# An attention and mixture-of-experts kernel: address loads, padding, table, scatters, identity and shift rows moved in its order

**Profile.** How to read it: one execution, slowest core, us unless ns; L and a number is a source line. 1 busy time by engine, 2 the same in 40 slices (tenths; PEclk the granted TensorE clock), 3 DMA queues, 4 the chain that set the end, 5 groups by cost and what they waited for, 6 DMA issues and landing times.

```text
span 762.0 us, 16201 instructions
## 1 busy us (share of the span) xinstructions
PE 676.5 (89%) x5614; PEld 431.7 (57%) x5614; DVE 556.9 (73%) x1501; ACT 441.2 (58%) x927; POOL 296.7 (39%) x391
## 2 busy tenths in 40 slices
PE   4899999799999999999999999999999886999910
PEld 2555545355554455555455655554558785999910
DVE  5788888578998888899888799987243663444436
ACT  3007677466767676676766676758545442555506
POOL 7001233112122861312574122158214472776555
PEclk9558999989999999999999999999999998999965
DMA  3415204511330442332154143001616675977144
GB/s 101 81 25 79 85 3 68 77 27 26 75 99 3 87 107 35 49 70 81 23 107 86 17 84 86 1 21 39 202 51 189 211 222 174 352 240 233 49 157 175
DMA packets 56351, 74.20 MB, mean 97 GB/s; under 512 B 8381, under 2 KB 38847, under 8 KB 56272
## 3 DMA queue, kind: packets, MB, share of 16 engines
q1 hardware_dynamic: 47456, 60.37, 32.2%
q0 software_dynamic: 4544, 8.47, 3.5%
q10 hardware_dynamic: 4272, 4.35, 1.8%
HBM read 41.78 MB, written 14.76 MB: 74 GB/s over the span
## 4 chain that ended last, share of the span: by engine, by line
PE 71%; DVE 14%; DMA 6%; issue 3%; ACT 2%; SPq 1%; ACTq 1%; POOL 1%; POOLq 0%; DVEq 0%
PE o_bank L1334 17%; PE ring_max L1297 14%; PE ring_exp L1318 13%; DVE neg L880 7%; PE hp L1797 5%; PE yp L1809 5%; PE ring_max L1302 3%; PE side L1364 2%; PE ring_max L1445 2%; PE side L1350 2%; DMA high<-rows_dram 2%; PE ring_exp L1434 1%; ACT pt L763 1%; DMA q_st<-shift_t 1%; PE ring_max L1434 1%
## 5 line engine op out<-in xcount | busy, mean ns | idle before, releaser
L763 ACT ACTIVATE pt<-ring_exp 128x512 f32<-128x512 f32 (+2 forms) x640 | 319.1, 558 | 208.9 <-PE ring_exp L1318 203.2
L880 DVE TENSOR_REDUCE neg<-ring_max 128x1 f32<-128x512 f32 (+3 forms) x640 | 370.2, 630 | 54.3 <-PE ring_max L1302 38.3
L1297 PE MATMUL ring_max<-k_st,q_st 62*128 62x512 f32 (+3 forms) x768 | 269.1, 435 | 14.6 <-DMA k_st<-qk 8.4
L1318 PE MATMUL ring_exp<-q_st,k_st 64*128 64x512 f32 (+3 forms) x768 | 242.9, 411 | 6.9 <-DMA q_st<-shift_t 5.0
L1297 PEld LDWEIGHTS ring_max<-k_st,q_st 62*128 62x128 f32 x768 | 134.8, 197 | 99.8 <-DVE neg L880 82.3
L1334 PE MATMUL o_bank<-pt,v_aug 128*32 128x512 f32 (+3 forms) x1536 | 165.9, 504 | 9.6 <-issue 9.1
L1318 PEld LDWEIGHTS ring_exp<-q_st,k_st 64*128 64x128 f32 x768 | 127.3, 189 | 67.9 <-ACT pt L763 38.3
L642 POOL TENSOR_SCALAR_AFFINE_SELECT pt<-pt 128x512 f32<-128x512 f32 x128 | 81.8, 640 | 187.8 <-ACT pt L763 182.6
L1302 PE MATMUL ring_max<-mask_r,mask_l 64*128 64x64 bf16 x1024 | 112.0, 202 | 0.0
L657 POOL DMA_INDIRECT rows_dram<-rows,row_i x64 | 62.7, 979 | 18.8 <-issue 18.7
L1302 PEld LDWEIGHTS ring_max<-mask_r,mask_l 64*128 64x128 bf16 x1024 | 56.7, 101 | 20.2 <-issue 7.0
(11 more groups left out here) (211 smaller groups left out, 746.5 us busy)
## 6 DMA issues: line engine op xcount, KB each, us to landing
w<-in_w_all SPq DMA_DIRECT2D x16, 578.0 KB, 5.1
rows<-x_dram SPq DMA_DIRECT2D x16, 256.0 KB, 5.2
q_st<-high SPq DMA_DIRECT2D x60, 64.0 KB
k_st<-high SPq DMA_DIRECT2D x60, 64.0 KB
q_st<-qk SPq DMA_DIRECT2D x60, 64.0 KB
k_st<-qk SPq DMA_DIRECT2D x60, 64.0 KB
rooms<-in_w_all SPq DMA_DIRECT2D x6, 578.0 KB, 3.8
rooms<-in_w_all SPq DMA_DIRECT2D x8, 322.0 KB, 3.1
```

The lines of the kernel that those rows point to most:

```text
L763: act.activation(pt[:, slot, head_slice(heads), 0:w], ring_exp[(FILL0[g] + k) % RING_EXP][:, 0:len(heads) * w] .rearrange("p (h w) -> p h ...
L880: dve.tensor_reduce(neg[:, q % 2, piece, head_slice(heads), i], ring_max[n % RING_MAX][:, 0:len(heads) * w].rearrange("p (h w) -> p h w", ...
L1297: last = pe.matmul(out, q_st[rows, q, h // 2, P * i:P * (i + 1)], k_st[rows, q, h // 2, k0:k0 + w], start=True, stop=not diag)
L1318: last = pe.matmul(ring_exp[s % RING_EXP][:, place * w:(place + 1) * w], k_st[rows, q, h // 2, P * j:P * (j + 1)], q_st[rows, q, h // 2, q ...
```

**Old kernel.**

| what | value |
|---|---|
| median of 3 runs | 769.16 us (760.93 to 771.09) |
| the profiled execution: its own time, its span | 763.73 us, 762.0 us |
| mean granted clock of TensorE in it | 0.936 |
| TensorE busy | 676.5 us (89%) |
| VectorE, ScalarE, GpSimd busy | 556.9 us (73%), 441.2 us (58%), 296.7 us (39%) |

**Task.**

```python
def attn(x, W_attn, b_attn, W_proj, b_proj):
    q, k, v = heads((x @ W_attn.T + b_attn))        # NH = 16, HD = 8
    q, k = q * f, k * f                             # f = cos + sin, by position
    att = softmax(where(causal, q @ k.T / sqrt(HD), min))
    return (att @ v) @ W_proj.T + b_proj

def moe(x, Wr, br, W1, b1, W2, b2):
    logits = x @ Wr + br
    gate = softmax(where(top 2 of logits, logits, -inf))
    h = relu(einsum('td,edh->teh', x, W1) + b1)
    y = einsum('teh,ehd->ted', h, W2) + b2
    return einsum('ted,te->td', y, gate)

x = layernorm(x + attn(x))
x = layernorm(x + moe(x))
```

**Modification.** SyncE's refills (`load_early`) load both addresses into registers before they wait for the slot; `refill_early` is gone. For the rooms all addresses are loaded first, then the weights go out, and only the rows stay behind the waits for scatters and padding. The padding rows and the four pieces of the late table come one early block sooner. LATE_SCATTERS is 7 instead of 9, GpSimd issues two more early blocks before the hand-over, and its wait for the scatters at the end is taken out. The second stage uses the first one's identity. In a unit, the shift rows are issued before the stack of the next batch.

```diff
@@ constants @@
-LATE_SCATTERS = 9
+LATE_SCATTERS = 7
@@ SyncE, unit(b, q) @@
-            if q == 2:
-                if not (isinstance(b, int) and b == B - 1):
-                    stack(b + 1, 1)
-            if q == 3 and not (isinstance(b, int) and b == B - 1):
-                stack(b + 1, 2)
             if not absent(b, q, "mt+"):
                 shift_rows(b + (q + 1) // 4, (q + 1) % 4, side_at(b, q, "mt+"))
-            if q == 1 and not absent(b, q, "q0+"):
-
-                stack(b + 1, 0)
+            if q > 0 and not (isinstance(b, int) and b == B - 1):
+                stack(b + 1, q - 1)
 
@@ SyncE, the early blocks and the rooms @@
             n = i % EARLY_SLOTS
             row = sp.value_load(table_early[0:1, 1, i:i + 1], min_val=0, max_val=REGION * E)
+            wrow = sp.value_load(table_early[0:1, 0, i:i + 1], min_val=0, max_val=P * (E - 1))
+            if i >= EARLY_SLOTS:
+
+                sp.wait_ge(early_y_ready, i - EARLY_SLOTS + 1)
             sp.dma_start(xin_e[n], rows_dram[bass.ds(row, BLK), :].rearrange("(j p) c -> p j c", p=P))\
               .then_inc(early_rows_in[n], 16)
-            wrow = sp.value_load(table_early[0:1, 0, i:i + 1], min_val=0, max_val=P * (E - 1))
             sp.dma_start(up_e[n], w_all[bass.ds(wrow, P), 0:w1]).then_inc(early_w_in[n], 16)
             sp.dma_start(down_e[n], w_all[bass.ds(wrow, P), w1:]).then_inc(early_w_in[n], 16)
-
-        def refill_early(i):
-
-            sp.wait_ge(early_y_ready, i - EARLY_SLOTS + 1)
-            load_early(i)
 
...
         sp.wait_ge(late_tab_done, 1)
+        late_rows = [sp.value_load(table[0:1, 1, n:n + 1], min_val=0, max_val=REGION * E) for n in range(ROOMS)]
+        late_w = [sp.value_load(table[0:1, 0, n:n + 1], min_val=0, max_val=P * (E - 1)) for n in range(ROOMS)]
+        for n in range(ROOMS):
+
+            sp.wait_ge(early_y_ready, max(i for i in range(EARLY) if i % EARLY_SLOTS == n + 1) + 1)
+            sp.dma_start(rooms[:, n, 0:WROW], w_all[bass.ds(late_w[n], P), :]).then_inc(room_w_in[n], 16)
         for half in range(2):
             sp.wait_ge(scattered[half], ROWS_STEP * B)
         sp.wait_ge(padded, 16 * (E + 1))
         for n in range(ROOMS):
-
-            sp.wait_ge(early_y_ready, max(i for i in range(EARLY) if i % EARLY_SLOTS == n + 1) + 1)
-            row = sp.value_load(table[0:1, 1, n:n + 1], min_val=0, max_val=REGION * E)
-            sp.dma_start(xin_e[n + 1], rows_dram[bass.ds(row, BLK), :].rearrange("(j p) c -> p j c", p=P))\
+            sp.dma_start(xin_e[n + 1], rows_dram[bass.ds(late_rows[n], BLK), :].rearrange("(j p) c -> p j c", p=P))\
               .then_inc(room_rows_in[n], 16)
-            wrow = sp.value_load(table[0:1, 0, n:n + 1], min_val=0, max_val=P * (E - 1))
-            sp.dma_start(rooms[:, n, 0:WROW], w_all[bass.ds(wrow, P), :]).then_inc(room_w_in[n], 16)
 
@@ GpSimd @@
-        for i in range(len(POOL_FIRST), 5):
+        for i in range(len(POOL_FIRST), 7):
             scatter_early(i)
         inverse_std(B - 1, 1)
-        scatter_early(5)
+        scatter_early(7)
         scatter(B - 1, range(JR))
-        for i in range(6, EARLY - LATE_SCATTERS):
+        for i in range(8, EARLY - LATE_SCATTERS):
             scatter_early(i)
         scatter(B - 1, range(JR, 2 * JR))
-        for half in range(2):
-            pool.wait_ge(scattered[half], ROWS_STEP * B)
@@ ScalarE @@
-            if i >= EARLY - 4:
-                pad_rows(range(2 * (i - EARLY + 4), 2 * (i - EARLY + 4) + 2))
+            if EARLY - 5 <= i < EARLY - 1:
+                pad_rows(range(2 * (i - EARLY + 5), 2 * (i - EARLY + 5) + 2))
@@ VectorE @@
                     one_hots(B - 1, half, part)
+            if job == "rk1-":
+                late_table(0)
             finish_early(IN_UNIT + n)
             if job == "y1-":
...
         for i in range(IN_UNIT + len(FLUSH), EARLY):
-            if i - IN_UNIT - len(FLUSH) < 4:
-                late_table(i - IN_UNIT - len(FLUSH))
+            if i - IN_UNIT - len(FLUSH) < 3:
+                late_table(i - IN_UNIT - len(FLUSH) + 1)
             finish_early(i)
@@ experts @@
-    ident = sb("ident2", [P, P], F32)
...
         pool.memset(minus_half[:, :], -0.5).then_inc(const_set, 1)
-        pool.memset(ident[:, :], 0.0).then_inc(const_set, 1)
-        pool.wait_ge(const_set, 2)
-        pool.affine_select(out=ident[:, :], in_=ident[:, :], compare_op=ALU.not_equal, fill=1.0, base=0,
-                           pattern=[[-1, P]], channel_multiplier=1).then_inc(const_set, 1)
...
-                wait_apart(pool, (const_set, 3), (y_ready, SLOTS * g + s + 1))
+                wait_apart(pool, (const_set, 1), (y_ready, SLOTS * g + s + 1))
...
-        dve.wait_ge(const_set, 3)
...
-        pe.wait_ge(const_set, 3)
```

More of the change, by code:

```diff
@@ L207, in attention @@
 def attention(nc, ctx, x, xT, ropeT, wqkvT, bqk, bv_rows, wpT, bp_rows, wr, br_rows, x1_dram, rows_dram, y_dram, w_all, carry, table,
-              y_early, dest_early, early_written, rooms, room_w_in, room_rows_in):
+              y_early, dest_early, early_written, rooms, room_w_in, room_rows_in, ident):
     def sb(name, shape, dt):
@@ L219, in sem @@
         return ctx.enter_context(nc.semaphore(name))
-    ident = sb("ident", [P, P], F32)
     ident_b = sb("ident_b", [P, P], BF16)
@@ L558, in _ @@
         for i in range(EARLY_SLOTS, EARLY_SLOTS + IN_UNIT):
-            refill_early(i)
+            load_early(i)
         store_x1(B - 1, 0)
-        refill_early(7)
+        load_early(7)
         load_rows(B - 1, 0)
         for i in range(8, 11):
-            refill_early(i)
+            load_early(i)
         store_x1(B - 1, 1)
-        refill_early(11)
+        load_early(11)
         load_rows(B - 1, 1)
         for i in range(12, EARLY):
-            refill_early(i)
+            load_early(i)
         sp.wait_ge(late_tab_done, 1)
+        late_rows = [sp.value_load(table[0:1, 1, n:n + 1], min_val=0, max_val=REGION * E) for n in range(ROOMS)]
[3 more added lines that the diff above has]
+            sp.dma_start(rooms[:, n, 0:WROW], w_all[bass.ds(late_w[n], P), :]).then_inc(room_w_in[n], 16)
         for half in range(2):
@@ L1509, in experts @@
 def experts(nc, ctx, rows_dram, y_dram, table, w_all, out, y_early, dest_early, early_written,
-            rooms, room_w_in, room_rows_in):
+            rooms, room_w_in, room_rows_in, ident):
     def sb(name, shape, dt):
@@ L1844, in program @@
         early_written = outer.enter_context(nc.semaphore("early_written"))
+        ident = outer.enter_context(nc.sbuf_tensor("ident", [P, P], F32))
         rooms = outer.enter_context(nc.sbuf_tensor("rooms", [P, ROOMS, WROW + BT * ROW], F32))
@@ L1849, in program @@
             attention(nc, ctx, x, xT, ropeT, wqkvT, bqk, bv_rows, wpT, bp_rows, wr, br_rows, x1_dram, rows_dram,
-                      y_dram, w_all, carry, table, y_early, dest_early, early_written, rooms, room_w_in, room_rows_in)
+                      y_dram, w_all, carry, table, y_early, dest_early, early_written, rooms, room_w_in, room_rows_in, ident)
         with ExitStack() as ctx:
             experts(nc, ctx, rows_dram, y_dram, table, w_all, out, y_early, dest_early, early_written, rooms,
-                    room_w_in, room_rows_in)
+                    room_w_in, room_rows_in, ident)
 def rope_rows():
```

**Outcome.** The kernel now needs 1.1% less time.

The kernel after took 756.76 us (median of 10 runs, 753.16 to 759.88) where the kernel before took 765.21 us (median of 10 runs, 758.87 to 771.09). The ratio is 0.9892 with a 95% interval of 0.9861 to 0.9923: 8.3 us of 765.21, clear of the noise and under 2%.

What follows compares the result with a forecast made beforehand. Around the hand-over only latency was taken to bound the kernel; TensorE fills the second stage. Terms 3.8 + 1.7 + 2.5 = 8.0 us off the 769.16 us median gave 761, set to 759.5 given earlier runs' spread, range 751 to 767.

Steps and rivals of the forecast that it cites:

- Shift rows ahead of stacks change an order in which neither was late: 0.: In the attention units, issuing shift rows before the next batch's stack was counted as worth 0 us.
- Instead of 642.0, at about 638.2: 3.8 us: At the hand-over between stages, TensorE would turn the second stage's first block at about 638.2 us, gaining 3.8 us.
- VectorE's last early block would set the start: At the hand-over, VectorE's last y_early, ending at 637.74 us, would set the barrier once SyncE and identity were off the path.
- With a gap under 2 us I expect the short time, 1.7 us more.: After the hand-over, the first eight hp matmuls would take the next eight's 1.91 us instead of 3.62, gaining 1.7 us.
- TensorE waited 5.2 us in all for such rows, and I count half, 2.5 us.: In the early blocks, loading refill addresses before the wait would bring refills forward, saving 2.5 of 5.2 us of waits.
- Stacks that arrive late, 18 us slower: Stacks queued behind shift rows would delay score matmuls 1.5 us in each of twelve units, giving 779 us; slower 0.03.
- The scatters moved forward are worth nothing: In the second stage, earlier scatters would gain nothing, because GpSimd catches up with that stage anyway.
- Gained before it reaches the end one for one: In the second stage TensorE is busy 82.00 of 82 us, so time gained earlier would reach the end in full.

**Why the prediction held in its total, and which steps missed.**

The prediction said 759.5 us, from a sum of 8.0 us gained. The gain was 8.3 us. The total is right, two of its steps are right, and three missed, one up and two down; that they nearly cancel is luck.

- **Main cause of the measured outcome.** Two waits of TensorE went away. One is a stall of 5.0 us at the start of the fourth unit of the first batch, with a stretch at half clock behind it: moving one stack behind the shift rows in that one place, and nothing else, gave a ratio of 0.9921, 6.1 us. The other is the hand-over between the stages: with the hand-over edits alone (shared identity, padding and table a block sooner, room addresses and weights ahead of the waits, scatters forward) the ratio was 0.9932, 5.2 us. Their sum is more than the 8.3 us of the whole change; each is known to about 2.5 us, so the sum of 11.3 and the 8.3 can both be true. In the trace after, about 4.4 us of the first gain are given back by 275 us, 3.6 of them where a stretch at half clock stands.
- **"Shift rows ahead of stacks change an order in which neither was late: 0."** This step failed, both ways. The shift rows were late once: 16 KB took 9.27 us from issue to landing behind 32 stack transfers of 64 KB, and TensorE waited 4.99 us. The step looked at when SyncE issues (the rows went out right after they were ready) and not at when the transfer lands, and the list of waits had the 5.0 us in it. As the trace shows it, SyncE issued 2.1 MB in 22.7 us, and the DMA engines moved about 70 GB/s, which takes 30 us. The Trainium skill, DMA: Bandwidth & Descriptors, "Queues, rings and completion order", says that each DMA engine takes the descriptors of one ring in the order in which they were put there; by that rule the small transfer lands only after the backlog, and the trace agrees: SyncE's queue had moved the 2.1 MB by about 146 us, and the rows landed at 149.65. The new order also has a price, which the step put at nothing: 32 stack transfers now stand ahead of a store at 193 us, the sixth shift rows go out 1.6 us later for it, and TensorE waits 0.80 us at 210.15. With one stack moved in one place alone neither happens.
- **What the stall cost besides itself.** After 5 us without work TensorE's granted clock was 0.50 of full speed (1.2 instead of 2.4 GHz) for 10 us, and without the stall the way from the fourth to the fifth shift rows took 29.8 instead of 37.7 us. The Trainium skill, TensorE: Matmul & The Clock Gate, Part 1, says that the throttled state is the default and activity releases it; by that rule a stall is paid twice, and the trace agrees, with 7.9 us for a wait of 5.0 us.
- **"Instead of 642.0, at about 638.2: 3.8 us" for the hand-over.** Right. From the last early block's down matmuls to the first transposes of the second stage were 7.41 us before and 3.46 us after, 3.95 us less. The reasoning, that it takes the edits together, is right as well: the shared identity alone left the stretch to the second room's hp matmuls at 12.06 us (before 12.69), the identity and the new order of the room transfers without earlier padding at 12.13 us, and all together made it 8.14 us. That VectorE's last early block would set the start is right, but not alone: the room rows, which the prediction did not price, took 4.7 to 4.9 us to land and came in the same half microsecond. With the hand-over edits alone it was these rows that TensorE waited for last (1.68 us).
- **"With a gap under 2 us I expect the short time, 1.7 us more."** Missed. The gap was 1.44 us, and the first eight hp matmuls still took 3.49 us (before 3.62, at full clock 1.89). The short gap did not keep the clock up: over these matmuls it was granted at 0.54 of full speed, before 0.50. Another 0.6 us of the stretch were gained, 0.5 of them where the second transposes no longer stand apart from the first and wait for their rows.
- **"TensorE waited 5.2 us in all for such rows, and I count half, 2.5 us."** Missed. With the refill addresses loaded ahead of the wait, alone, the ratio was 0.9995 (0.9945 to 1.0045), and TensorE's waits for refill rows were 5.5 us. The median time to landing rose from 2.3 to 2.7 us. Why a row sent sooner takes longer was not tested; the DMA engines are 0.5 to 1.0 busy there, in stretches of 5 us from 596 to 631 us. In the kernel after these waits were 7.2 us, and between the fifteenth shift rows and the last early block it took 1.2 us more than the kernel before.
- **Stacks that arrive late, 18 us slower, as the strongest way to slower:** it did not happen. From 60 to 540 us the trace after lists no wait of TensorE for a stack transfer; what the stacks delayed was the store behind them.
- **"The scatters moved forward are worth nothing"** was not tried alone. GpSimd waits for VectorE again at the end of the second stage in both traces. "Gained before it reaches the end one for one" is right: from the second room's hp matmuls to the end of the span are 114.7 us before and 114.3 after.

The steps that missed (0 for about 6, 1.7 for 0, 2.5 for 0) nearly cancel, so a total that close says little about them. What stays open is why slow-clock stretches turn up elsewhere once the stall is gone, and so how much of its 7.9 us is kept: 4 us in the trace after, 6.1 us by the times of the kernel with the one stack moved. A single pair of traces says little here, as the times show: with the one stack moved the fastest of 10 runs took 761.07 us and the slowest 765.53, where the kernel before beside it took 762.85 to 772.84 in 19 runs. The fastest gained 1.8 us, the slowest 7.3.

**What to carry to other kernels.**

A small transfer that gates the next matmuls belongs ahead of bulk transfers in its queue, moved only where it is late, since a backlog that is moved stands in front of something else: here it cost 1.6 us one unit later. Whether a transfer is late is read from issue to landing, not from the issue: an issuing engine that runs ahead of the DMA engines hides a backlog. The engine named as the releaser at a barrier is only the last of several; taking it away is worth the distance to the next one, which here was 0.6 of 5.4 us. A list of all waits of the bounding engine, each set against each edit, would have found the 5.0 us that the sum left out.

**What the runs showed of the hardware that was not expected.**

- The clock fell to half with no long stall ahead of it. In the kernel after, it did at about 248 us (columns: PE, PEld, DVE, ACT, POOL busy, clock, DMA share, GB/s):

```profile
240.00:245.00 5.00, 4.99 (x56) 2.37 (x55) 4.20 (x11) 3.02 (x7) 4.58 (x5) 1.00 0.26 55
245.00:250.00 5.00, 4.20 (x34) 2.82 (x33) 4.38 (x10) 3.16 (x8) 2.54 (x5) 0.75 0.57 101
250.00:255.00 5.00, 4.99 (x32) 2.60 (x36) 2.15 (x6) 1.57 (x4) 3.08 (x4) 0.50 0.55 89
```

  TensorE had been busy 4.99 of 5 us up to 245 us and 4.20 of 5 in the stretch where the clock fell, and the longest wait listed there is 0.52 us (for VectorE, up to 245.86). Its matmuls were of the same kinds as everywhere. It cost about 3.6 us (the lead over the kernel before fell from 7.51 us at the seventh shift rows to 3.96 at the eighth). The kernel with all units reordered had shorter such stretches at three places.
- The spread of one kernel goes with the granted clock. In the 19 runs of the kernel before that stood beside the one with one stack moved, the fastest took 762.85 us at a mean clock of 0.938 and the slowest 772.84 us at 0.928, and the correlation of time and clock over them is -0.83. What makes the clock differ from run to run is not known.
- Copies from SBUF to SBUF of 64 KB each, eight partitions wide, kept the DMA engines only about 0.5 busy and moved 67 to 71 GB/s from 136 to 144 us of the trace before, with hardly anything else to share them with.
- The same backlog of 32 stacks stood ahead of the shift rows in the second batch (issued 248.9 to 272.8 us) and did no harm. In the 4 us from 276 us on, right behind the shift rows at 275.12, the DMA share is down to 0.10, and no wait is listed; in the first batch it was 0.54 in the 4 us from 140 on, right behind those at 139.70. SyncE's queue had moved its 2.10 MB at about 276 us in the second batch, with the scatters' queue busy beside it, and at about 146 us in the first, 6 us behind the issue of the shift rows. Why the first one drains slower was not found.
